# Feeding the row maximum of the transposed attention scores through two extra contraction rows, placed by a small transfer, instead of a second matmul

### What does this kernel compute?

```python
x = ln(x + L0_attn(x))         # stage 0: relative position bias on the scores
x = ln(x + L0_xattn(x, ctx))   # tanh-mixed query, one head of 128
x = ln(x + L0_ffn(x))          # 4 rounds of a top-1 mixture of 16 experts
x = ln(x + L1_attn(x))         # stage 1: causal mask
x = ln(x + L1_xattn(ctx, x))   # stage 2: 16 heads, mask over (query, key)
x = ln(x + L1_ffn(x))          # quantised linear, depthwise convolution, linear
# inside each 16-head attention:
att = softmax((q @ k.T + bias_or_mask) * scale)    # q, k: 128 tokens x 8 channels per head
out = concat_heads(att @ v) @ Wo
```

### What does the change do?

The second matmul per head is gone. The transposed maximum is copied by ScalarE (32 rows only), and a transfer issued by ScalarE writes it into rows 48 and 49 of the query stack, a row for each of its two terms, for all 16 heads. Rows 48 and 49 of the key stack hold ones, written by a transfer from a small DRAM array, once for each of the two buffers before stage 0 and again before stage 1. `scores` now contracts rows 0 to 47, `scores_t` rows 0 to 49, so that the other rows need no clearing: the clearing by GpSimd, ScalarE and VectorE and the building of `m_rows` are removed. The order of a step on TensorE is new: scores half 0 (t), turning of the normalised output (t-4), product with v (t-2), scores half 1 (t), transposed scores half 0 (t-1), projection (t-4), turning back (t-3), turning of the maximum (t), transposed scores half 1 (t-1).

```diff
 restack(n), on the queue of SyncE, before the 12 transfers into the stack:
+                if n == 0:
+                    sp.wait_ge(ones_stored, 16)
+                if n == 1:
+                    sp.wait_ge(bias_spread, len(BIAS_TERMS))
+                if n == NCH:
+                    sp.wait_ge(w1_copied, NB * SECTIONS)
+                if n == NCH + 1:
+                    sp.wait_ge(y_ready, NB * SECTIONS)
                 if n in (0, 1, NCH, NCH + 1):
-                    sp.wait_ge((zeroed_0, zeroed_1)[p], 1 if n < NCH else 3)
+                    sp.dma_start(stack[ROWS:ROWS + 2, p, 1, :, :], ones_dram.ap()).then_inc(ones_placed[p], 16)
 scores_t:
-                        pe.matmul(dst[:, P * k:P * k + P], stack[:, p, 1, h, P * j:P * j + P],
-                                  stack[:, p, 0, h, P * j:P * j + P], start=False, stop=False,
-                                  skip_group_check=True)
-                        mm = pe.matmul(dst[:, P * k:P * k + P], m_rows[:, h, :], mt_sb[:, g % 2, :], start=False,
-                                       stop=(k == 3), skip_group_check=True)
+                        mm = pe.matmul(dst[:, P * k:P * k + P], stack[0:ROWS + 2, p, 1, h, P * j:P * j + P],
+                                       stack[0:ROWS + 2, p, 0, h, P * j:P * j + P], start=False, stop=(k == 3),
+                                       skip_group_check=True)
 attn_pe, before scores_t(t - 1, 0):
-                    pe.wait_ge(mt_free, t)
+                    if t - 1 in (0, CB, NSEQ, NSEQ + CB):
+                        pe.wait_ge(ones_placed[(t - 1) // CB % 2], 16 * (1 + (t - 1) // NSEQ))
+                    pe.wait_ge(m_placed, 16 * t)
 attn_act, between the two exponentials:
+                if t < g1:
+                    act.wait_ge(mt_ready, t + 1)
+                    if t >= 2:
+                        act.wait_ge(m_placed, 16 * (t - 1))
+                    act.copy(mt_sb[0:2 * H, t % 2, :], pb(7).bitcast(BF16)[0:2 * H, 0:P]).then_inc(mt_free, 1)
+                    act.wait_ge(mt_free, t + 1)
+                    act.dma_start(stack[ROWS:ROWS + 2, t // CB % 2, 0, :, P * (t % CB):P * (t % CB) + P],
+                                  mt_sb[0:2 * H, t % 2, :]).then_inc(m_placed, 16)
 attn_dve:
-                    dve.wait_ge(mt_ready, t + 1)
-                    if t >= 2:
-                        dve.wait_ge(st_ready, 2 * t - 2)
-                    dve.tensor_copy(mt_sb[:, t % 2, :], pb(7).bitcast(BF16)[:, 0:P]).then_inc(mt_free, 1)
 prep_act:
-            act.copy(big[:, 8192:16384].rearrange("p (n d) -> p n d", d=D), over(zero_t[:, :], 64)).then_inc(
-                zeroed_1, 1)
 prep_pool:
-            step(pool.memset(m_rows[:, :, :], 0.0))
-            for n in range(2):
-                step(pool.affine_select(out=m_rows[:, :, :], in_=m_rows[:, :, :], compare_op=ALU.not_equal, fill=1.0,
-                                        base=-H * n, pattern=[[-1, H], [0, P]], channel_multiplier=1))
-            pool.memset(big[:, 0:8192], 0.0).then_inc(zeroed_0, 1)
 before stage 1, ScalarE (VectorE clears the other halves):
-            act.copy(big[:, 4096:8192].rearrange("p (n d) -> p n d", d=D), over(zero_t[:, :], 32)).then_inc(zeroed_0, 1)
```

More of the change, by code:

```diff
@@ L35 @@
 TERMS = 6
+ROWS = TERMS * HD
 Q_TERMS = (0, 0, 0, 1, 1, 2)
@@ L53, in decoder @@
         parts_dram = [[nc.dram_tensor(f"parts_{w}{p}", [3, D, CT], BF16) for w in "qk"] for p in range(2)]
+        ones_dram = nc.dram_tensor("ones_rows", [P, P], BF16)
         bias_dram = nc.dram_tensor("bias_rows", [2, 3, 2 * P, H], BF16)
@@ L88, in decoder @@
         p_t = sb("p_t", [P, CT])
-        m_rows = sb("m_rows", [P, H, P], BF16)
         wt = sb("wt", [P, 13, D])
@@ L139, in decoder @@
         slots_zero = sem("slots_zero")
-        zeroed_0 = sem("zeroed_0")
-        zeroed_1 = sem("zeroed_1")
+        ones_stored = sem("ones_stored")
+        ones_placed = sem2("ones_placed")
+        m_placed = sem("m_placed")
         pool_step = sem("pool_step")
@@ L439, in scores @@
                         h = 8 * half + 4 * b + k
-                        mm = pe.matmul(dst[:, P * k:P * k + P], stack[:, p, 0, h, P * j:P * j + P],
-                                       stack[:, p, 1, h, P * j:P * j + P], start=False, stop=(k == 3),
+                        mm = pe.matmul(dst[:, P * k:P * k + P], stack[0:ROWS, p, 0, h, P * j:P * j + P],
+                                       stack[0:ROWS, p, 1, h, P * j:P * j + P], start=False, stop=(k == 3),
                                        skip_group_check=True)
@@ L479, in attn_pe @@
                     scores(t, 0)
-                if g0 <= t - 1 < g1:
-                    pe.wait_ge(mt_free, t)
-                    scores_t(t - 1, 0)
                 build_at(last, t, 0, lambda *b: build_pe(pe, *b))
@@ L492, in attn_pe @@
                     pe.transpose(pb(7)[:, 0:P], onorm[:, :], ident[:, :]).then_inc(oh_ready, 1)
+                if g0 <= t - 2 < g1:
+                    g = t - 2
+                    p, j = g // CB % 2, g % CB
+                    pe.wait_ge(exp_done, 2 * g + 2)
+                    if g:
+                        pe.wait_ge(o_copied, g)
+                    pe.wait_ge(build_free, nbuild(g // CB, "v") + 1)
+                    for h in range(H):
+                        r, q = 32 * (h % 4), h // 4
+                        mm = pe.matmul(pb(4)[r:r + 32, P * q:P * q + P], vpad[:, p, j, h, :],
+                                       probs[g % 2][:, P * h:P * h + P], start=True, stop=True,
+                                       skip_group_check=True)
+                    mm.then_inc(av_done, 1)
                 if t < g1:
@@ L495, in attn_pe @@
                 if g0 <= t - 1 < g1:
-                    scores_t(t - 1, 1)
+                    if t - 1 in (0, CB, NSEQ, NSEQ + CB):
+                        pe.wait_ge(ones_placed[(t - 1) // CB % 2], 16 * (1 + (t - 1) // NSEQ))
+                    pe.wait_ge(m_placed, 16 * t)
+                    scores_t(t - 1, 0)
                 if g0 <= t - 4 < g1:
@@ L519, in attn_pe @@
                     pe.transpose(pb(7).bitcast(BF16)[:, 0:P], nparts[:, :], ident_b[:, :]).then_inc(mt_ready, 1)
[L520 to L533, removed]
+                if g0 <= t - 1 < g1:
+                    scores_t(t - 1, 1)
                 beside(t - g0)
@@ L548, in attn_act @@
             for t in range(g0, g1 + 4):
-                if g0 <= t - 1 < g1:
-                    exp_of(t - 1, 0)
                 build_at(last, t, 0, lambda *b: build_act(act, *b))
@@ L557, in attn_act @@
                     act.copy(oh[:, :], pb(7)[:, 0:P]).then_inc(oh_made, 1)
-                if g0 <= t - 1 < g1:
-                    exp_of(t - 1, 1)
-                build_at(last, t, 1, lambda *b: build_act(act, *b))
                 if g0 <= t - 2 < g1:
@@ L566, in attn_act @@
                     act.copy(osb[g % 2][:, :], pb(4)).then_inc(o_copied, 1)
+                if g0 <= t - 1 < g1:
+                    exp_of(t - 1, 0)
+                build_at(last, t, 1, lambda *b: build_act(act, *b))
+                if t < g1:
[6 more added lines that the diff above has]
+                                  mt_sb[0:2 * H, t % 2, :]).then_inc(m_placed, 16)
+                if g0 <= t - 1 < g1:
+                    exp_of(t - 1, 1)
                 beside(t - g0)
@@ L652, in attn_dve @@
                                       along(rden[:, :], HD), ALU.mult).then_inc(on_ready, 1)
-                if t < g1:
-                    dve.wait_ge(mt_ready, t + 1)
-                    if t >= 2:
-                        dve.wait_ge(st_ready, 2 * t - 2)
-                    dve.tensor_copy(mt_sb[:, t % 2, :], pb(7).bitcast(BF16)[:, 0:P]).then_inc(mt_free, 1)
                 build_at(last, t, 1, lambda *b: build_dve(dve, *b))
@@ L700, in prep_sp @@
             load(score_scale[:, 0:1], bass.AP(a["L0_attn_temperature"].tensor, 0, [[0, P], [1, 1]]))
+            sp.wait_ge(const_made, ONES_AT)
+            sp.dma_start(ones_dram.ap(), ones_b[:, :]).then_inc(ones_stored, 16)
             for k in range(3):
@@ L745, in prep_act @@
             act.wait_ge(const_made, CONSTS)
-            act.wait_ge(bias_spread, len(BIAS_TERMS))
-            act.copy(big[:, 8192:16384].rearrange("p (n d) -> p n d", d=D), over(zero_t[:, :], 64)).then_inc(
-                zeroed_1, 1)
         LATE = 2 + 3 + 1 + 4 + 4 + 4 + 1 + 1 + FC
@@ L752, in decoder @@
         CONSTS = 2 + 4 + 4 + 1 + 4
+        ONES_AT = 2 + 4 + 4 + 1
         def prep_pool(pool):
@@ L1096, in decoder @@
         cmp_sb = sb("cmp_sb", [P, NB * E])
-        PREP_STEPS = 8 + 2 + 2
+        PREP_STEPS = 8 + 1
         ROUTE = {5: ["weigh0"], 6: ["turn0"], 7: ["weigh1"], 8: ["turn1", "logits0"], 9: ["logits1"], 10: ["shift"],
@@ L1656, in _ @@
             build_first(NCH, lambda *b: build_act(act, *b))
-            act.wait_ge(w1_copied, NB * SECTIONS)
```

(8 more changed lines are left out.)

### Where does the old version spend its time?

The page is one execution under the profiler, slowest core; times in us unless marked ns, Lnnn a source line. Parts: engine busy times, 40 slices in busy tenths (PEclk is TensorE's granted clock), DMA queues, the critical chain, the costliest instruction groups (busy, mean ns, idle before and its releaser), DMA issues.

```text
span 1132.2 us, 24939 instructions
## 1 busy us (share of the span) xinstructions
PE 919.4 (81%) x8826; PEld 741.4 (65%) x8826; DVE 563.6 (50%) x1691; ACT 531.1 (47%) x959; POOL 198.4 (18%) x228
## 2 busy tenths in 40 slices
PE   3399999674289999899989999927999999988782
PEld 2166666442289898889888899915676677664441
DVE  4345665556523223231313142427777877764757
ACT  1533333222156657566656666633444444353532
POOL 7111100000302222324232423031111101100000
PEclk9999999898589999999999999959999999999986
DMA  5633120068022222222222323152222232200000
GB/s 148 153 94 94 41 64 2 1 188 253 28 75 74 73 80 76 77 71 87 71 79 71 96 68 96 55 137 84 75 72 82 74 83 81 85 2 1 0 19 19
DMA packets 106120, 85.80 MB, mean 76 GB/s; under 512 B 10512, under 2 KB 96272, under 8 KB 106000
## 3 DMA queue, kind: packets, MB, share of 16 engines
q1 hardware_dynamic: 101584, 74.71, 23.1%
q0 software_dynamic: 4416, 9.45, 2.9%
HBM read 53.28 MB, written 29.80 MB: 73 GB/s over the span
## 4 chain that ended last, share of the span: by engine, by line
PE 48%; DVE 17%; POOL 10%; DMA 9%; issue 7%; ACT 6%; SPq 2%; ACTq 0%; POOLq 0%; DVEq 0%
PE bank L1358 7%; PE bank L1348 7%; POOL slots_x L1172 4%; POOL scratch_b L1180 4%; PE bank L455 3%; PE bank L530 3%; DVE nmax L614 3%; PE bank L440 3%; PE bank L467 3%; PE bank L464 3%; PE bank L432 2%; DMA big<-parts_k 2%; DVE x_all L596 2%; DMA rest<-slots_x 2%; PE bank L1495 2%
## 5 line engine op out<-in xcount | busy, mean ns | idle before, releaser
L1358 PE MATMUL bank<-big,qkp 128*128 x1472 | 198.8, 279 | 6.8 <-ACT qkp L1380 5.9
L1348 PE MATMUL bank<-qkp 128*128 128x128 f32 x1472 | 199.9, 280 | 5.2 <-ACT qkp L1374 3.4
L545 ACT ACTIVATE scratch_e<-bank,score_scale 128x1024 f32<-128x1024 f32 x96 | 107.0, 1115 | 203.3 <-PE bank L467 203.3
L1348 PEld LDWEIGHTS bank<-qkp 128*128 128x128 f32 x1472 | 182.7, 195 | 9.0 <-ACT qkp L1374 5.6
L1358 PEld LDWEIGHTS bank<-big,qkp 128*128 128x128 f32 x1472 | 181.3, 194 | 9.7 <-issue 9.6
L1397 DVE COPY qkp<-bank 128x128 f32<-128x128 f32 x184 | 53.2, 290 | 234.6 <-PE bank L1339 198.2
L614 DVE TENSOR_REDUCE nmax<-bank 128x8 f32<-128x1024 f32 x96 | 117.4, 1223 | 99.8 <-PE bank L440 99.2
L1374 ACT COPY qkp<-big 128x512 f32 x184 | 113.7, 618 | 89.0 <-issue 55.8
L1380 ACT ACTIVATE qkp<-bank 128x512 f32<-128x512 f32 x184 | 109.2, 593 | 37.9 <-PE bank L1348 29.8
L464 PE MATMUL bank<-big 128*128 128x128 bf16 x768 | 106.9, 220 | 0.0
L467 PE MATMUL bank<-mt_sb,m_rows 128*128 128x128 bf16 x768 | 106.8, 220 | 0.0
(11 more groups left out here) (249 smaller groups left out, 1380.5 us busy)
## 6 DMA issues: line engine op xcount, KB each, us to landing
rest<-slots_x SPq DMA_DIRECT2D x40, 256.0 KB
big<-parts_q SPq DMA_DIRECT2D x72, 128.0 KB
big<-parts_k SPq DMA_DIRECT2D x72, 128.0 KB
slots_y<-scratch_b SPq DMA_DIRECT2D x20, 256.0 KB
slots_y<-chunks SPq DMA_DIRECT2D x20, 256.0 KB
parts_q<-qkp SPq DMA_DIRECT2D x12, 384.0 KB, 2.5
parts_k<-qkp SPq DMA_DIRECT2D x12, 384.0 KB, 2.6
big<-in_L_ffn_W SPq DMA_DIRECT2D x1, 4096.0 KB, 20.9
```

The source lines that it names most:

```text
L545: act.activation(probs[g % 2][:, 1024 * half:1024 * half + 1024], bank[1][:, :], ACT.Exp, scale=score_scale[:, s:s + 1]).then_inc(exp_done, 1)
L1348: mm = pe.matmul(pb(2 + j % 2)[:, P * c:P * c + P], w1_block[j % 2][:, P * c:P * c + P], xsT_sb[j % 2], start=True, stop=True, skip_group_ ...
L1358: mm = pe.matmul(pb(6 + j % 2)[:, 0:D], hT_sb[j % 2][:, P * c:P * c + P], w2_sb[:, bass.ds(e + P * c, D)], start=(c == 0), stop=(c == FC - 1))
```

### What were the times without the change?

| what | us |
|---|---|
| median of 3 runs (lowest, highest) | 1139.21 (1133.01, 1140.76) |
| the profiled execution's own time | 1133.97 |
| its span | 1132.2 |
| busy: TensorE matmul / VectorE / ScalarE / GpSimd | 919.4 / 563.6 / 531.1 / 198.4 |
| window 760 to 1000 us (stages 1 and 2): TensorE / VectorE / ScalarE busy of 240 | 216.6 / 181.5 / 98.2 |
| second matmul per head, line 467: count, total busy | 768, 106.8 |
| one maximum of 8 heads, line 614: mean | 1.223 |
| one exponential of 8 heads, line 545: mean | 1.115 |

### What was predicted before the run?

TensorE was taken to bound the attention stages. Gains of 14 + 15 + 4 = 33 us, less about 3 us for delayed transfers, gave 30 us off 1139 us: 1109 us, range 1092 to 1128 us.

### What happened to the run time?

The edit cost 5.4% of the run time.

The changed kernel takes 1197.84 us (median of 4 runs, 1194.92 to 1207.48) against 1138.32 us before: ratio 1.0544, 95% interval 1.047 to 1.0619. It is slower by 5%, where 1109 us was forecast. The profiled execution after took 1207.48 us, its span is 1205.7 us.

What follows compares the result with a forecast made beforehand.

Steps and rivals of the forecast that it cites:

- The transfer: Small transfer of the maximum in each step: should land undisturbed; about 3 us charged for steps where the restacking delays it.
- strongest way to slower: Small transfer queues behind restacking, 3 us late in half the steps: 70 us lost, about 1176 us; slower by over 1% 0.09.
- The matmuls taken out: Attention stages: 16 matmuls fewer a step, 43.5 us over 48 steps; counted 14 us in stage 0, 15 in stages 1 and 2.
- a loop that runs from TensorE over ScalarE and VectorE back to TensorE: Stages 1 and 2: serial loop estimated at 6.6 us against about 7.0 us a step, so half of 29 us counted.
- The bound: Attention stages: TensorE bounds a 32.0 us chunk of stages 1 and 2, with denser work in stage 0.
- The clearing: Start: GpSimd's 6.92 us on the chain removed, 4 us counted; before stage 1: ScalarE's 3.51 us removed, nothing gained.

### Why was the prediction wrong?

The forecast was 1109 us, 30 us less than before; the kernel became some 60 us slower instead. The lengths below are those of the profiled executions, from the first scores to the last product with v. The granted clock was 1.00 in stage 0 of every one of them.

| kernel | stage 0, us | stages 1 and 2, us | granted clock in stages 1 and 2 |
|---|---|---|---|
| before | 165.7 | 263.6 | 0.99 |
| before, scores over 48 rows | 179.5 | 282.5 | 0.97 |
| before, without the second matmul | 154.6 | 253.2 | 0.98 |
| changed | 183.3 | 319.8 | 0.86 |
| changed, no wait for the transfer | 183.3 | 291.4 | 0.94 |
| changed, all 128 rows and the clearing | 162.0 | 282.2 | 0.93 |
| the same, no wait for the transfer | 158.6 | 252.1 | 0.98 |

**The main cause, which the prediction put at nothing: narrow and full matmuls in turn.** The prediction counted only a gain from rows that are no longer read, and took a score matmul over 48 or 50 rows to cost what one over 128 rows costs. By itself it does (0.055 us from one to the next in either kernel). But the score matmuls come in groups of four, each behind mask or bias matmuls over 128 rows. Behind one of these, a weight load over 128 rows started 0.01 us after the matmul's start and hid under it; a load over 48 rows started only 0.32 us after it, and the next 128-row matmul started some 0.1 us late again. A group of one mask matmul and four score matmuls took 0.65 us in place of 0.45, eight times a step. Put back to 128 rows, with the clearing that this needs, the changed kernel took 1150.3 us in place of 1197.8: the narrow rows cost 48 us net of the clearing. In the kernel before, 48 rows for the scores alone, with nothing else changed, made it 1165.7 us against 1133.8. In stage 0, where the clock was the same in all, they made 21 us (183.3 against 162.0). So the rows that were no longer read were worth clearing, which cost some 5 us at the start.

The Trainium skill, "TensorEngine Tiling (Array Packing)", says in its section "Key Properties" that changing the tiling mode drains the TensorE, and under "Performance Considerations" that a contraction of up to 64 rows belongs to a mode of row tiling. The trace agrees with a drain at each change: about 0.1 us in either direction. That it is this mode which changes is not shown, and only 48 and 50 rows were run, so where the limit lies is not shown either.

**The transfer: the mechanism was named, the size was not.** The prediction charged 3 us in all for steps in which the restacking (the 12 transfers that lay the next chunk into the stack) delays the small transfer of the maximum, and kept 1176 us as its strongest way to slower. On the chain the transfer took 5.4 to 8.1 us from issue to landing in one step of every chunk, in which the restacking was under way. In most steps without it, the last of its packets in the trace ended 1.5 us after the issue. With the rows at 128, writing it where nothing waits for it brought 1150.3 down to 1119.3 us: 31 us, half clock behind the wait included. With narrow rows, leaving out the wait brought 10 us by the medians (1197.8 to 1187.4) and 30 us between the profiled executions (1207.5 and 1177.2), so its price there is not settled. Nor is it settled whether the two causes simply add: by the medians the narrow rows cost 48 us with the wait and 68 us without it (1187.4 against 1119.3), by the profiled executions 57 and 56 us, all net of the clearing. The Trainium skill, "DMA: Bandwidth & Descriptors", section "Issuing engines are not separate DMA queues", says that transfers of different issuing engines run on the same 16 DMA engines and interleave; the landing of 8 KB in up to 8.1 us, issued from another engine than the restacking, agrees with it.

**The matmuls taken out: right in kind, too large.** The prediction gave 29 us for them, 14 in stage 0 and 15 in stages 1 and 2, having already halved TensorE's 29 us there for a loop that runs from TensorE over ScalarE and VectorE back to TensorE. Taken out of the kernel before, with nothing else changed, they gave 21 us: stage 0 became 11 us shorter, stages 1 and 2 became 10 us shorter, and a chunk of four steps in stage 2 went from 32.0 to 30.7 us. TensorE spends 3.6 us of a chunk on them, and its waits for VectorE's maximum and residual sum grew by some 1.8 us a chunk. The bound was right for the kernel before, but VectorE stood only just behind it.

**The clearing.** The prediction counted 4 us at the start; the first scores began 2.9 us earlier (41.73 against 44.66 us). It counted nothing before stage 1, where the stretch from the experts to the first scores went from 28.0 to 28.5 us.

**The new order.** With the maximum not waited for and all rows at 128, the new order took 1119.3 us against 1114.7 us for the old order without the second matmul. Its first scores came 3 us later and its stage 0 was 4 us longer, stages 1 and 2 were 1 us shorter. So the order and the work for the transfer together cost about 5 us; they are not what made the kernel slower.

The sum as the runs show it, one way through: 1136 before, 21 off for the matmuls, 5 on for order and issue, 31 on for the wait for the transfer, 48 on for the narrow rows net of the clearing, 1199 against the 1198 measured.

**What stays open: the clock.** A part of both costs came by the clock. In the profiled executions it was 0.86 in stages 1 and 2 of the changed kernel and 0.99 before. An estimate from these means: 90 us against some 5 us at the lower level of 1.2 GHz, which costs at most half of that, so up to some 42 of the 56 us by which these stages grew. The groups with narrow rows cost time at the full clock too: with narrow rows and no wait for the transfer a chunk of stage 2 took 34.7 us at a granted clock of 1.00, against 30.9 us with 128 rows and no wait, also at 1.00. The changed kernel had one chunk of 34.7 us as well, with the clock at 1.00 and 0.4 us of waiting for the transfer; its chunks of 40 us had 1.4 to 3.0 us of waiting and then some 10 us or more at half clock. Behind the idle stretch before stage 1 the half clock lasted longer with narrow rows whether or not TensorE waited for the transfer. Why it did, no run shows.

### What carries over to other kernels?

Before narrowing a matmul's contraction to skip a clearing or to save rows, look at what runs next to it: narrow matmuls among themselves kept their pace here, but every alternation with full ones cost about 0.1 us each way, which zeroed rows avoided for some 5 us of clearing at the start. A small transfer put into a loop has to be given the landing time that it has beside the other transfers of that loop, 5 to 8 us here. The wait for it can cost more than its own length, as the clock fell behind it. And matmuls removed from an engine with 90% busy time pay only until the next engine's chain is reached: here they gave back half of their price.

### What was not expected of the hardware?

Leaving out rows that hold zeros made matmuls slower as a group though none of them was slower by itself: 0.65 us in place of 0.45 for five matmuls, with the idle time in front of the weight load put down to no other engine (64.8 us over the scores, 61.2 us over the transposed scores). And the granted clock came back later with narrow rows (0.50 to 0.76 in the first 50 us of stage 1, 0.82 to 1.00 before), though TensorE was shown busy for 9.0 to 9.9 of every 10 us.
